# The last tile's Gram matrices of a recommendation tower, computed in two stages

## The diff under test

The 17 fetches of a tile are regrouped so that slots 1 to 8 are the last three groups (3, 4, 5). In the last tile these three groups all go through bank 1 of `ps_feat`. Its Gram is computed in two stages of 64 matmuls each: one for slots 9 to 20 (2 x 12 moving columns), one for slots 1 to 8 (2 x 8 moving columns); each stage has its own 16 picking copies on each of VectorE and ScalarE, and layer 1 of that tile adds chunks 2 to 4 after the first stage and chunks 0 and 1 after the second. GpSimd zeroes slots 1 to 8 of the last tile of `feat_T` before its fetches. The transposes of the last tile's first groups come later in layer 1 of the tile before, VectorE copies the third group only after the direct pairs, layer 2 of the tile before comes behind the first Gram stage, and in other tiles the direct pairs' transposes, the copy of group 4 (now ScalarE's) and layer 3 change places.

```diff
-FETCH_GROUPS = ((21, 22, 23, 24), (25, 26), (8, 9, 10, 11), (1, 2, 3), (4, 5), (6, 7))
+FETCH_GROUPS = ((21, 22, 23, 24), (25, 26), (9, 10, 11), (1, 2, 3), (4, 5, 6), (7, 8))
 
 GROUPS_IN_PHASE = ((), (), (), (), (5,))
 GROUPS_AFTER_PHASE = ((), (0, 1), (2,), (3, 4), ())
 
-GROUPS_AFTER = ((0,), (1, 2), (3, 4), (5,), ())
-GROUPS_AFTER_LAST = ((), (0, 1), (2,), (3,), ())
-LAST_GROUPS = (4, 5)
+GROUPS_AFTER = ((0, 1), (2, 3), (4,), (5,), ())
+GROUPS_AFTER_LAST = ((), (), (0, 1), (), (2,))
+
+LATE_GROUPS = (3, 4, 5)
+N_LATE = 8
...
+        def bank_of(t, k):
+
+            return 1 if t == nt - 1 and k in LATE_GROUPS else k % 2
+
         def bank_use(t, k):
 
-            return (len(range(k % 2, n_fg, 2)) + 1 - k % 2) * t + k // 2
+            before = (n_fg // 2 + 1 - bank_of(t, k)) * t
+            return before + sum(bank_of(t, i) == bank_of(t, k) for i in range(k))
 
         def direct_use(t):
-
-            return (len(range(0, n_fg, 2)) + 1) * (t + 1) - 1
+            return (n_fg // 2 + 1) * t + sum(bank_of(t, k) == 0 for k in range(n_fg))
 
...
+            nc.gpsimd.memset(feat_T[:, nt - 1, :, 1:N_LATE + 1], 0.0).then_inc(late_zero, 1)
...
+            def gram_step(t, u, i0, i1):
+
+                if u >= 2:
+                    pe.wait_ge(pairs_dve, u - 1)
+                    pe.wait_ge(pairs_act, u - 1)
+                for q in range(GB):
+                    for half in range(GS // GH):
+                        p0 = GS * (u % n_gb * GB + q) + GH * half
+                        out0 = Q * GH * half
+                        feats = feat_T[:, t, p0:p0 + GH, :]
+                        last = nc.tensor.matmul(ps_gram[out0:out0 + half_rows, buffer_of(u), q, :, i0 - 1:i1 - 1],
+                                                feats.rearrange("d g n -> d (g n)")[:, 0:half_rows],
+                                                feats[:, :, i0:i1], start=True, stop=True)
+                last.then_inc(gram_done, 1)
+
             def gram(t):
-                if t > 0:
-                    transpose_direct(t)
                 for k in (n_fg - 2, n_fg - 1):
                     pe.wait_ge(bank_copied[k % 2], bank_use(t, k) + 1)
                 if t == 0:
                     pe.wait_ge(pad_zero, 3)
                     pe.wait_ge(onehot_copied, n_phase)
                 for a in range(n_gb):
-                    u = t * n_gb + a
-                    if u == 1:
+                    if t == 0 and a == 1:
                         pe.wait_ge(onehot_copied, n_phase + 1)
-                    if u >= 2:
-                        pe.wait_ge(pairs_dve, u - 1)
-                        pe.wait_ge(pairs_act, u - 1)
-                    for q in range(GB):
-                        for half in range(GS // GH):
-                            p0 = GS * (a * GB + q) + GH * half
-                            out0 = Q * GH * half
-                            feats = feat_T[:, t, p0:p0 + GH, :]
-                            last = nc.tensor.matmul(ps_gram[out0:out0 + half_rows, buffer_of(u), q, :, 0:NSLOT],
-                                                    feats.rearrange("d g n -> d (g n)")[:, 0:half_rows],
-                                                    feats[:, :, 1:NSLOT + 1], start=True, stop=True)
-                    last.then_inc(gram_done, 1)
-                    if t == 0 and a == 0:
+                    gram_step(t, t * n_gb + a, 1, NSLOT + 1)
+                    if t > 0 and a == 0:
                         transpose_direct(t)
 
-            def layer_1(t):
-
+            def layer_1_dense(t):
                 if t == 0:
                     pe.wait_ge(w1_in, 16 * (N_CHUNK + 2))
                     pe.wait_ge(wd_ready, 1)
@@ -403,28 +415,59 @@
                     nc.tensor.matmul(h1_at(t, m), w1_dense[:, 0, m * P:(m + 1) * P], dense_T[:, t, :],
                                      start=(m == 0 or (t == nt - 1 and m == m1 // 2)), stop=False,
                                      skip_group_check=True)
+
+            def layer_1_chunks(t, m, c0, c1):
+                for c in range(c0, c1):
+                    last = nc.tensor.matmul(h1_at(t, m), w1_pair[:, c, m * P:(m + 1) * P], pairs[:, t % 2, c, :],
+                                            start=False, stop=(c == c1 - 1), skip_group_check=True)
+                return last
+
+            def layer_1(t):
                 groups = GROUPS_AFTER_LAST if t + 1 == nt - 1 else GROUPS_AFTER
-                if t + 1 < nt:
-                    for k in groups[0]:
-                        transpose_group(t + 1, k)
-                if t == nt - 1:
-                    layer_3(t - 1)
+                for k in groups[0]:
+                    transpose_group(t + 1, k)
                 pe.wait_ge(pairs_dve, n_gb * (t + 1))
                 pe.wait_ge(pairs_act, n_gb * (t + 1))
                 for m in range(m1):
-                    for c in range(N_CHUNK):
-                        last = nc.tensor.matmul(h1_at(t, m), w1_pair[:, c, m * P:(m + 1) * P],
-                                                pairs[:, t % 2, c, :], start=False, stop=(c == N_CHUNK - 1),
-                                                skip_group_check=True)
+                    last = layer_1_chunks(t, m, 0, N_CHUNK)
                     if m == m1 - 1:
                         last.then_inc(h1_mm, 1)
-                    elif t == nt - 1 and m == m1 // 2 - 1:
+                    if m == 0 and t >= 1:
+                        layer_3(t - 1)
+                    for k in groups[m + 1]:
+                        transpose_group(t + 1, k)
+
+            def last_tile(t):
+                transpose_direct(t)
+                early = max(k for k in range(n_fg) if k not in LATE_GROUPS)
+                for k in (early - 1, early):
+                    pe.wait_ge(bank_copied[bank_of(t, k)], bank_use(t, k) + 1)
+                pe.wait_ge(late_zero, 1)
+                for a in range(n_gb):
+                    gram_step(t, t * n_gb + a, N_LATE + 1, NSLOT + 1)
+                layer_2(t - 1)
+                layer_1_dense(t)
+                transpose_group(t, LATE_GROUPS[0])
+                pe.wait_ge(pairs_dve, n_gb * (t + 1))
+                pe.wait_ge(pairs_act, n_gb * (t + 1))
+                for m in range(m1):
+                    layer_1_chunks(t, m, LATE_CHUNKS, N_CHUNK)
+                for k in LATE_GROUPS[1:]:
+                    transpose_group(t, k)
+                layer_3(t - 1)
+                pe.wait_ge(bank_copied[1], bank_use(t, LATE_GROUPS[-1]) + 1)
+                for a in range(n_gb):
+                    gram_step(t, (t + 1) * n_gb + a, 1, N_LATE + 1)
+                pe.wait_ge(pairs_dve, n_gb * (t + 2))
+                pe.wait_ge(pairs_act, n_gb * (t + 2))
+                for m in range(m1):
+                    last = layer_1_chunks(t, m, 0, LATE_CHUNKS)
+                    if m == m1 - 1:
+                        last.then_inc(h1_mm, 1)
+                    elif m == m1 // 2 - 1:
                         last.then_inc(h1_half, 1)
-                    if m == 0 and 1 <= t < nt - 2:
-                        layer_3(t - 1)
-                    if t + 1 < nt:
-                        for k in groups[m + 1]:
-                            transpose_group(t + 1, k)
+                layer_2(t)
+                layer_3(t)
 
...
-            for t in range(nt):
+            transpose_direct(0)
+            layer_1_dense(0)
+            for t in range(nt - 1):
                 gram(t)
-                if 1 <= t < nt - 1:
+                if t > 0:
                     layer_2(t - 1)
+                    layer_1_dense(t)
                 layer_1(t)
-                if t == nt - 2:
-                    layer_3(t - 1)
-                    transpose_group(nt - 1, LAST_GROUPS[0])
-                    layer_2(t)
-                    transpose_group(nt - 1, LAST_GROUPS[1])
-            layer_2(nt - 1)
-            layer_3(nt - 1)
+            last_tile(nt - 1)
 
...
-            for t in range(nt):
-                for u in range(t * n_gb, (t + 1) * n_gb):
-                    dve.wait_ge(gram_done, u + 1)
-                    if u == t * n_gb:
-                        dve.wait_ge(bank_copied[0], direct_use(t) + 1)
-                    for g in range(GS // 2):
-                        for r in range(4):
-                            last = pick(nc.vector.tensor_copy, u, g, r)
-                    last.then_inc(pairs_dve, 1)
-                if 1 <= t < nt - 1:
+            for t in range(nt - 1):
+                for a in range(n_gb):
+                    pick_step(t * n_gb + a)
+                if t > 0:
                     relu_2(t - 1)
-                if t + 1 < nt:
-                    copy_bank0(t + 1, (0,))
-                    if 1 <= t < nt - 2:
-                        copy_y(t - 1)
-                    copy_bank0(t + 1, (2,))
-                    direct_pairs(t + 1, 0, n_direct)
-                    if t == nt - 2:
-                        copy_y(t - 1)
```

(104 more changed lines are left out.)

## The program it belongs to

```python
e = jnp.stack([tbl_0[ids[:, 0]], tbl_1[ids[:, 1]],
...
tbl_25[ids[:, 25]]], axis=1)
combined = jnp.concatenate([dense_features[:, None, :], sparse_features], axis=1)
interactions = jnp.einsum('bnd,bmd->bnm', combined, combined)
interactions_flat = interactions[:, _TRIU_I, _TRIU_J]
z = jnp.concatenate([dense_features, interactions_flat], axis=1)
h = jnp.concatenate([z, r_dense_features], axis=1)
h = jnp.maximum(h @ W_top1 + b_top1, 0.0)     # 607 x 512
h = jnp.maximum(h @ W_top2 + b_top2, 0.0)     # 512 x 256
y = h @ W_top3                                # 256 x 1
```

## Baseline

| | before |
|---|---|
| median of three runs (lowest, highest) | 113.19 us (112.32, 114.45) |
| profiled execution: time, span | 112.45 us, 110.6 us |
| TensorE matmul busy (share of the span) | 95.0 us (86%) |
| TensorE weight load busy, overlapping it | 83.1 us (75%) |
| VectorE, ScalarE busy | 77.0 us (70%), 55.3 us (50%) |
| GpSimd busy | 70.0 us (63%) |
| granted TensorE clock | full in all 40 slices of the span |
| chain that ended last | GpSimd's fetches 58%, issue 19%, TensorE 11%, DMA 4%, VectorE 4% |

### Profiler output for the unedited kernel

The page is one execution under the profiler, slowest core; times in us unless marked ns, Lnnn a source line. Parts: engine busy times, 40 slices in busy tenths (PEclk is TensorE's granted clock), DMA queues, the critical chain, the costliest instruction groups (busy, mean ns, idle before and its releaser), DMA issues.

```text
span 110.6 us, 2678 instructions
## 1 busy us (share of the span) xinstructions
PE 95.0 (86%) x1010; PEld 83.1 (75%) x1010; DVE 77.0 (70%) x302; ACT 55.3 (50%) x130; POOL 70.0 (63%) x76
## 2 busy tenths in 40 slices
PE   5599999999999997996958999669995478896982
PEld 4258778888888885976948999469994367896981
DVE  5799999999997993195991985953941991285040
ACT  4175997999979414592251931127900032283200
POOL 2787787877877777776777767777677773000000
PEclk9999999999999999999999999999999999999999
DMA  2899968899798111211122211122111211000000
GB/s 53 271 281 399 369 223 244 347 326 334 261 310 304 50 47 55 68 52 47 47 65 62 56 47 47 53 62 56 53 47 56 62 47 47 9 0 6 0 0 1
DMA packets 6605, 13.48 MB, mean 122 GB/s; under 512 B 1920, under 2 KB 2688, under 8 KB 6592
## 3 DMA queue, kind: packets, MB, share of 16 engines
q1 hardware_dynamic: 4416, 8.84, 23.7%
q0 software_dynamic: 2176, 4.46, 13.2%
HBM read 13.30 MB, written 0.00 MB: 120 GB/s over the span
## 4 chain that ended last, share of the span: by engine, by line
POOL 58%; issue 19%; PE 11%; DMA 4%; DVE 4%; POOLq 1%
POOL rows L313 58%; DVE pairs L244 3%; PE ps_h L443 3%; PE ps_h L416 2%; DMA rows<-in_tbl,idx 2%; PE ps_feat L416 2%; PE ps_gram L386 2%; DMA idx<-in_ids 2%; POOLq L98 1%; PE ps_feat L443 1%; PE ps_feat L356 1%; PE ps_h L452 1%; DVE stage L525 0%; PE ps_feat L363 0%; DVE y_sb L531 0%
## 5 line engine op out<-in xcount | busy, mean ns | idle before, releaser
L313 POOL DMA_INDIRECT rows<-in_tbl,idx x68 | 69.2, 1018 | 21.7 <-issue 20.4
L244 DVE COPY pairs<-ps_gram 27x80 f32<-27x80 f32 x64 | 14.9, 232 | 12.9 <-PE ps_gram L386 7.7
L490 DVE TENSOR_SCALAR onehot<-ids_all,row_of 128x1024 fp32r<-128x1024 int16 (+1 forms) x35 | 22.1, 700 | 0.8 <-DMA ids_all<-in_ids_onehot 0.8
L344 PE MATMUL ps_gram<-onehot,tbl_hi 128*128 128x512 f32 x72 | 19.9, 427 | 1.5 <-DVE onehot L490 1.4
L416 PE MATMUL ps_h<-pairs,w_sb 128*128 128x128 f32 x140 | 18.0, 276 | 2.1 <-DVE pairs L244 2.1
L210 ACT COPY feat_T<-ps_feat 128x256 f32<-128x256 f32 (+2 forms) x15 | 6.6, 456 | 26.2 <-PE ps_feat L356 26.2
L344 PEld LDWEIGHTS ps_gram<-onehot,tbl_hi 128*128 128x128 f32 x72 | 14.0, 203 | 6.0 <-issue 2.1
L416 PEld LDWEIGHTS ps_h<-pairs,w_sb 128*128 128x128 f32 x140 | 16.6, 192 | 2.4 <-DVE pairs L244 2.4
L344 PE MATMUL ps_gram<-onehot,tbl_lo 128*128 128x512 f32 x72 | 17.5, 394 | 0.0
L244 ACT COPY pairs<-ps_gram 27x80 f32<-27x80 f32 x64 | 14.0, 218 | 4.9 <-PE ps_gram L386 4.1
L386 PEld LDWEIGHTS ps_gram<-feat_T 128*59 128x59 f32 x512 | 14.3, 134 | 2.2 <-issue 2.2
(11 more groups left out here) (41 smaller groups left out, 69.0 us busy)
## 6 DMA issues: line engine op xcount, KB each, us to landing
stage<-in_tables_onehot SPq DMA_DIRECT2D x8, 512.0 KB, 5.8
w_sb<-in_w_sb SPq DMA_DIRECT2D x7, 256.0 KB, 4.7
rows<-in_tbl,idx POOLq DMA_INDIRECT x68, 2.5
ids_all<-in_ids_onehot SPq DMA_DIRECT2D x4, 256.0 KB, 6.1
w_sb<-in_W_top SPq DMA_DIRECT2D x1, 512.0 KB, 5.2
stage<-in_tables_onehot SPq DMA_DIRECT2D x1, 384.0 KB, 3.8
dense_T<-in_dense_t SPq DMA_DIRECT2D x1, 256.0 KB, 7.7
dense_sb<-in_dense SPq DMA_DIRECT2D x1, 256.0 KB, 5.9
```

Source lines behind the costliest of these rows:

```text
L244: return copy(pairs[Q * r:Q * r + NF, t % 2, :, p0:p0 + GB], src)
L313: pool.indirect_dma_start(rows[:, t % 2, rows_slot(n), :], None, tables[f][:, :], bass.IndirectOffsetOnAxis(ap=idx[:, c:c + 1], axis=0),). ...
L344: last = nc.tensor.matmul(ps_onehot[:, v % 2, e, :], part[:, slot, c * P:(c + 1) * P], onehot[:, (n_oc * v + c) % n_ring, e, :], start=(c ...
L490: nc.vector.tensor_scalar(onehot[:, u % n_ring, :, :].rearrange("p h b -> p (h b)")[:, 0:n], ids_all[:, h0:h0 + n], row_of[:, c:c + 1], No ...
```

## Measured

The edit cost 8.4% of the run time.

The changed kernel takes 122.21 us (median; 121.86 to 125.04), against 112.78 us for the kernel before, now measured four times (112.32 to 114.45): 1.084 times as long, with a 95% interval of 1.075 to 1.093. This factor leaves out the one execution of either kernel that was over 1.5% longer than that kernel's fastest. The profiled execution took 121.86 us with a span of 120.0 us, against 110.6 us.

A forecast was written before the change was run, and what follows sets the result against it. GpSimd's fetches set the pace until about 94 us, then TensorE's last-tile chain; layer 1 ending at 109.5 against 105.70, less overlaps, gave 3.2 us more: 116.4 us, 8 times in 10 between 113.9 and 118.2.

The forecast's parts named there:

- The direction and the chain: Last tile: TensorE idles from about 87.4 us, second stage starts near 102.5, layer 1 ends at 109.5 against 105.70.
- Gram stages cost the same whatever their width: Last tile's Gram: each narrow stage costs nearly what the whole did, 3.6 us; 64 more matmuls are added.
- Its second reason: For equal stage cost: layer 3's loads take 0.13 us each with one moving column, layer 1's records 0.12 with 128.
- the rival by which the time goes with the moving columns: Gram stages take 2.2 and 1.5 us, picks bound the second; 0.5 us more, 113.7 us; no separate chance given.
- Where the new work stands: Layer 2, 2.0 us, comes in order behind the first Gram stage and ahead of the second on TensorE.
- Correcting the sum for overlaps: Last tile's chain: adjoining stretches overlap by about 0.1 us six times, so 3.2 us more is counted.
- the late transposes with the copies between and behind them: Ahead of the second Gram stage: two transposes with the copy between them and the one behind, 1.9 us.
- the second stage with the last picks: Second Gram stage from 102.5 to 106.1 us, then the last eight picks at 1.5 us.
- Taking every length at full clock: Last tile's lengths taken from rows of the earlier trace; 4.9 us of span behind layer 1 left alone.

## Afterwards

### Why the prediction was wrong: the chain grew by what was forecast, and the clock fell on top of it

**The main cause.** Of the 9.4 us by which the span grew (110.6 to 120.0), 3.9 are a longer chain of work on TensorE and 5.5 are two falls of its clock to half. TensorE now idles for 3.1 us ahead of the first Gram stage (87.0 to 90.1 us) and for shorter times around the second. In the traced execution of a kernel with these stretches filled by matmuls that are never read, the last tile ran at full clock: 24.1 us from the start of the first Gram stage to the end. That stage started at 90.4 us in the changed kernel, so its order of work is worth 114.5 us of span at full clock, 3.9 above 110.6. The other 5.5 us are seen one by one against that run: first Gram stage 5.34 instead of 3.65, layer 2 of the third tile 3.50 instead of 2.05, the late chunks of layer 1 3.75 instead of 2.03, the rest of the tail 5.67 instead of 5.02; together 5.5.

**The direction and the chain: right.** The prediction said that the new order gives TensorE too much to do behind the direct pairs: TensorE would idle from about 87.4 us until VectorE had done the 21 direct pairs and the copy behind them, start the first stage near 90.5, reach the second near 102.5 and end layer 1 near 109.5. Measured: idle from 87.0, copy done at 89.9, first stage at 90.41; at full clock the second stage 11.7 us behind it, at 102.1, and layer 1's end 19.1 behind it, at 109.5.

**Gram stages cost the same whatever their width: right.** The prediction took 3.6 us for a stage of 64 matmuls with 24 or 16 moving columns, from the row that 40 columns take 3.67. Its second reason, 0.13 us with one moving column in layer 3, is a row of weight loads; layer 3's matmuls, 0.50 us for four records in the same trace, bear it out. Measured at full clock: 3.65 and 3.65; the rival by which the time goes with the moving columns had 2.2 and 1.5. So the change put 3.65 us of additional TensorE work on the chain; it won back 2.7 us of layer 1's chunks and some of the picks.

**Where the new work stands: right.** The prediction put layer 2 of the third tile on the chain behind the first stage. With layer 2 moved ahead of the stage, into the idle stretch, the kernel took 118.7 us instead of 122.2. Its place on the chain is worth 1.1 us of that, not the 2.0 of its own length: at full clock the second stage then starts 10.55 us behind the first instead of 11.69, since the early chunks have to wait for their picks. The rest is clock. With both stages 40 columns wide besides, a traced execution kept the full clock until its work was over and had a span of 113.4 us, those 1.1 below 114.5.

**Correcting the sum for overlaps: slightly wrong.** The sum came to 3.8 us more, and the prediction took off 0.6 for stretches that overlap at their ends. At full clock it is 3.9, for other terms were too low by as much: the late transposes with the copies between and behind them took 2.3 us instead of 1.9, the second stage with the last picks 5.3 instead of 5.1.

**Taking every length at full clock: the step that failed.** The prediction priced the last tile by rows taken while the clock was full and said that behind layer 1 "4.9 us of span follow that the change leaves alone". The page of before showed a full clock in every slice, and the prediction didn't ask what the new idle stretch, 3 us that it had itself forecast, would do to it. The clock fell to 1.2 GHz two microseconds behind that stretch and stayed there for 6.8 us, and fell again at 109.0 us for another 6.8 us: 5.5 us of span that the sum had at nothing. Nor does one page speak for every execution: of 15 further ones of the kernel before, measured later, seven had a mean granted clock of 1.0 and took 111.2 to 112.6 us; eight had 0.955 to 0.985, and the three at 0.955 took 114.6 to 115.0.

**What brings the falls: the first is shown, the second in part.** With the 3.1 us of idle time ahead of the first stage left as it was, the first fall was there, with narrow stages and also with both widened to 40 columns, where it came as the stage began. In the five traced executions with matmuls in that stretch, useless ones (two) or layer 2 (three), there was none. So in these traces, two against five, idleness brought it. The Trainium skill, page "TensorE: Matmul & The Clock Gate", section "What's actually happening", says that the clock is set by how busy TensorE has lately been, at either of two levels, 1.2 and 2.4 GHz; the traces agree for this fall, which took the clock to 0.50 behind 3.1 us of idle time. The second is another matter: it came in all three traced executions with a narrow second stage and idle time around it, and in one of two with that idle time filled, while TensorE's records were unbroken; it did not come in the two with 40 columns, which had that idle time. With layer 2 moved ahead, widening both stages took the time from 118.7 to 116.1 us although the work is no less; the 95% intervals of the two factors, 1.037 to 1.070 and 1.030 to 1.044, still overlap. So the second fall went with the narrow stage in four traces of five, and with idle time in three of them. Each run has one trace; how much of the second fall is width and how much idleness stays open.

### What to carry to other kernels

Work brought forward into a wait is free only if the engine that does it has the room and nothing new holds it up: add up what stands behind the last new wait on the engine, here 19 us of TensorE's chain, at full clock, behind VectorE's direct pairs, and put work that is ready (layer 2 here) into the wait. Cutting a matmul's moving operand is worth little where its length doesn't set the pace: split in two, the Gram cost twice. And when a change leaves TensorE idle for some microseconds, price what follows at half clock as one of the cases, with the rows of the trace that show how much work follows; and read the mean granted clock of several executions, not of the profiled one alone, before taking a full clock for granted.

### What the runs showed of the hardware that was not expected

- The clock fell in unbroken work: in one trace, in a stage with 16 moving columns and 59 stationary ones and without idle time (busy 1.00 in each microsecond from 102 us on), it fell at 104.9 us.
- 64 Gram matmuls took 3.65, 3.65 and 3.67 us with 16, 24 and 40 moving columns, 28.5 to 28.7 ns a record.
- The falls come at other places in other executions: in three traces of kernels that share the work ahead of the last tile with the changed kernel, the clock also fell there for 3.4 to 6.8 us (at 67.4, 68.9 and 71.3 us), and the last tile's first stage started 0.8 to 2.4 us later than in the traces without such a fall that come nearest. Each came within 1.4 us behind a wait of 2.1 to 2.2 us for fetched rows; the changed kernel's trace has the same wait (2.15 us) and no fall there.
